# Moving three node stages of a two-layer graph network into the loops beside them

## The chip, the cores and the metric

One core of one Trainium2 chip. The time is the device time of one execution in microseconds (us). TensorE is PE in the profile, its weight loads PEld, VectorE is DVE, ScalarE ACT, GpSimd POOL, and SyncE, which only starts transfers here, SP.

## The reference, cut to what matters

6250 nodes of 256 features, 106,250 edges sorted by their end node (`dst`), all in float32.

```python
h = relu(layernorm(x))
x = x + attention(h, edges)        # 8 heads: q.k over edges, softmax per end node, sum of p*v, @ Wo.T + bo
h = relu(layernorm(x))
x = x + convolution(h, node_vec1, src, dst, edge_attr_4, edge_attr_8)
# convolution: s = h @ sc_w, y = h @ lin1_w (both times node_vec1), edge weights w = silu(es @ fc_w1) @ fc_w2,
# messages from y[src], w and the edge attributes, summed per dst, @ lin2_w, times node_vec1
```

## The kernel before, in words

Five stages follow each other, and each is a block of its own, so the next begins when all engines have left the one before.

1. `nodes_before_attention`. x is loaded in five pieces of ten node tiles (a tile is 128 nodes; there are 50). VectorE first works out tables of the edge lists (`Tables.work_out`), then `row_stats` of all 50 tiles, then one set of scales, and only then ScalarE (`relu`, L314) and TensorE (L341, L350) go through the tiles; VectorE adds the bias (L433) and SyncE stores rows of `kv_table` and `q_table` in DRAM.
2. `attention_edges`. 104 chunks of 1024 edges, in a loop unrolled by four (`walk`). GpSimd fetches the rows of `kv_table` for a chunk with eight indirect transfers (L552) into one of four buffers, which come free with the messages four chunks earlier. VectorE's program for step c: `multiply` and `add_up` (L573, L578) for halves 0 and 1 of chunk c, then `run` (L594, a scan) and `spread` (L600) for chunk c-1, `sums` (L615, into `attn_sum`) for chunk c-2, `messages` (L606) for c-1. TensorE: `sums` (L749), `queries` (L718), `turn_scores` (L731), `turn_sums` (L757), `subtract_top` (L737, L739). ScalarE builds the selection matrices (L653 to L672), takes the exponentials (L676, L680) and copies the partial sums (`keep`, L685). Every `sums` on VectorE begins with a `value_load` of the chunk's first node.
3. `nodes_between`. x is loaded again, GpSimd adds `bo`, and for each tile: turn the sums (L1370), divide (`invert` L1233, `normalise` L1239), turn, times Wo (L1386), add to x (L1245), statistics (L1249, L1253, L1260), root on ScalarE (L1322), relu (L1327), turn, two products (L1404, L1405), and out go a row block of `y_table` and one of `skip_table`. Six tiles are in work at a time.
4. `convolution_edges`. 208 steps of 512 edges. GpSimd makes four indirect transfers a step from `y_table` (L1507), the rest goes into `conv_sum`.
5. `nodes_after`. For each tile ScalarE copies its columns of `conv_sum` (L1988 to L1990), TensorE makes four products of 256 columns (L2002), VectorE adds them to `skip_table`'s rows (L1979), SyncE stores the output.

A wide variant of 2 and 4 is taken where a test on the edge lists (`K.wide`) asks for it. `exists(c)` leaves out the parts of steps at either end.

Of the kernel before, what the change touches and what calls it, by code (L numbers as in the profile page):

```python
# [24 lines left out]
P = 128  # L25
# [26 lines left out]
CONV_NODES = 36  # L52
NEG = -1e30
# [3 lines left out]
def build(nc, a):  # L57

    with ExitStack() as whole:
# [11 lines left out]
        with ExitStack() as zero:  # L71
            tables = Tables(nc, zero, a, K, dst_rows, near_rows, new_rows, win_rows)
            nodes_before_attention(nc, a, K, tables, kv_table, q_table)
        with ExitStack() as one:
            acc = one.enter_context(nc.sbuf_tensor("attn_sum", [P, AGG0, N_PAD], F32))
            signals = AttentionSignals(nc, one)
            places = [one.enter_context(nc.semaphore(n)) for n in ("s_places_in", "s_places")]

            wide = nc.values_load(K.wide[0:1, 0:1], min_val=0, max_val=1)
            with nc.If(wide < 1):  # L80
                attention_edges(nc, a, K, acc, kv_table, q_table, dst_rows, win_rows, s_turn, signals)
            with nc.Else():
                window_places(nc, a, K, 1, "attn", *places)
                attention_edges_wide(nc, a, K, acc, kv_table, q_table, near_rows, new_rows, s_turn, signals, 1, P, 2)
            nodes_between(nc, a, K, acc, y_table, skip_table)
        with ExitStack() as two:
# [4 lines left out]
            with nc.If(wide < 1):  # L91
                convolution_edges(nc, a, K, acc, y_table, s_turn, signals)
            with nc.Else():  # L93
                window_places(nc, a, K, 1, "wide", *places)
                convolution_edges_wide(nc, a, K, acc, y_table, s_turn, signals)
            nodes_after(nc, a, K, acc, skip_table)


class Constants:


    def __init__(self, nc, ctx):
# [6 lines left out]
        self.place = sb("place", [P, AGG0, P])  # L109
# [30 lines left out]
class Tables:  # L140


    def __init__(self, nc, ctx, a, K, dst_rows, near_rows, new_rows, win_rows):
# [15 lines left out]
        self.over = sb("over", [1, 4])  # L159
        self.s_in, self.s_v, self.s_out = (ctx.enter_context(nc.semaphore(n))  # L160
                                           for n in ("s_in", "s_prep", "s_prep_out"))

    def load(self, sp):
        K, a = self.K, self.a
        for dst, src in ((self.ends[:, 0, :], a["first"]), (self.ends[:, 1, :], a["last"]),
                         (self.ends[:, 2, :], a["mid"]),
                         (self.lin_i[:, :], a["dst_line"]), (K.ident[:, :], a["ident"]),
                         (K.iota[:, :], a["iota"].to_broadcast([P, P])), (K.place[:, :, :], a["place"]),
# [13 lines left out]
    def work_out(self, v):  # L182
        K, lin, rel, near, new, span = self.K, self.lin, self.rel, self.near, self.new, self.span
        first, last, mid = (self.ends_f[:, k, :] for k in range(3))
        own = HALO + 1
        step = Count(v, self.s_v)
        v.wait_ge(self.s_in, 16 * 9)
        step(v.tensor_copy(lin[:, :], self.lin_i[:, :]))

        for into, n in ((rel, HALF * P), (near, P)):  # L190
            step(v.tensor_tensor(into[:, :].rearrange("c (t e) -> c t e", e=n),
                                 lin[:, own:own + CHUNK].rearrange("c (t e) -> c t e", e=n),
                                 lin[:, own:own + CHUNK:n].unsqueeze(2).to_broadcast([CHUNKS, CHUNK // n, n]),
                                 ALU.subtract))

        step(v.tensor_tensor(new[:, :], lin[:, 1:own + CHUNK + HALO], lin[:, 0:CHUNK + 2 * HALO], ALU.not_equal))
        step(v.tensor_scalar(new[:, :], new[:, :], NEG, None, ALU.mult))

        step(v.tensor_copy(self.ends_f[:, :, :], self.ends[:, :, :]))
# [5 lines left out]

        step(v.tensor_tensor(self.same[:, 0, 1:], mid[:, :EDGE_TILES - 1], first[:, 1:], ALU.is_equal))
        step(v.tensor_tensor(self.same[:, 1, 1:], last[:, :EDGE_TILES - 1], mid[:, 1:], ALU.is_equal))
        step(v.tensor_reduce(self.over[:, 2:4], self.same[:, :, 1:], AX_X, ALU.max))
        step(v.tensor_tensor(self.over[:, 2:3], self.over[:, 2:3], self.over[:, 3:4], ALU.max))
        step(v.tensor_tensor(K.wide[:, 0:1], self.over[:, 0:1], self.over[:, 2:3], ALU.max))  # L210
        step(v.tensor_copy(K.wide[:, 1:2], self.over[:, 1:2]))
# [26 lines left out]
def window_places(nc, a, K, per, name, s_in, s_v):  # L238

    with ExitStack() as ctx:  # L240
# [4 lines left out]
        def _(sp):  # L245
            places.load(sp)

# [20 lines left out]
class NodePass:  # L268

# [1817 lines left out]
```

## Time and profile before

| | |
|---|---|
| median of 3 runs | 2679.55 us (2677.81 to 2679.70) |
| profiled execution | 2676.98 us, its span 2675.2 us |
| stage 1, to its last addition | 0 to 198.6 us |
| attention, first transfer to last sum | 206.2 to 1300.7 us |
| node stage between, to VectorE's last instruction | 1300.7 to 1485.2 us |
| convolution, from its first gather to its last sum | 1495.9 to 2572.9 us |
| last node stage | 2572.9 to 2675.2 us |

A row of the timeline has the start in us, the length in us, the engine, line and operation, what it writes and reads, and in brackets how long the engine was idle before it and what released it. Rows of stretches give each engine's busy time and its count of instructions, then TensorE's granted clock as a share of full speed (0.50 is 1.2 GHz, 1.00 is 2.4 GHz), the mean busy share of the DMA engines and what they moved.

### The profile page before, as it was taken

What the parts mean: (1) busy time and instruction counts of PE and PEld (TensorE: products, weight loads), DVE (VectorE), ACT (ScalarE), POOL (GpSimd) and SP (SyncE); (2) the same over time, 40 slices, a digit from 0 to 9 for tenths busy, and PEclk for the clock granted to TensorE, in tenths of its full rate; (3) what the DMA queues carried; (4) which work ended last, traced back from release to release, by engine and by line L of the source; (5) the groups of instructions that cost most, each with busy time, mean ns of one, the idle gap of its engine ahead of it and who ended that gap; (6) DMA issues with size and microseconds to landing.
All of it is one profiled execution on the core that took longest, in us unless ns stands there. A gap on an engine that the chain in (4) does not pass through costs nothing. (4 is left out here: it accounts for less than half of the span.)

```text
span 2675.2 us, 58205 instructions
## 1 busy us (share of the span) xinstructions
PE 2204.3 (82%) x13290; PEld 1609.3 (60%) x13290; DVE 2055.3 (77%) x3867; ACT 1500.1 (56%) x5345; POOL 1625.2 (61%) x1673
## 2 busy tenths in 40 slices
PE   1995787878787787878489699999999999999979
PEld 1653444444444444444377477777777777777768
DVE  6336888888888888888477688888888888888842
ACT  0324444444444444444266777777777777777746
POOL 0006777777777777776300577777777777777720
PEclk9996888888888888888699799999999999999989
DMA  5337888878787878787322333333333333333352
GB/s 168 141 141 222 238 240 234 235 228 240 229 239 230 239 230 238 232 236 219 127 79 90 116 106 106 108 107 107 106 107 107 107 107 107 107 107 106 107 160 76
DMA packets 244643, 429.91 MB, mean 161 GB/s; under 512 B 74066, under 2 KB 156754, under 8 KB 244470
## 3 DMA queue, kind: packets, MB, share of 16 engines
q0 software_dynamic: 106496, 327.26, 41.9%
q1 hardware_dynamic: 138102, 102.15, 12.4%
q8 instruction: 15, 0.25, 0.0%
q14 instruction: 30, 0.25, 0.0%
HBM read 388.85 MB, written 40.39 MB: 160 GB/s over the span
## 5 line engine op out<-in xcount | busy, mean ns | idle before, releaser
L552 POOL DMA_INDIRECT kv_f<-kv_table,idx_f x832 | 786.8, 946 | 479.0 <-issue 266.2
L1507 POOL DMA_INDIRECT y_c<-y_table,idx_c x832 | 810.4, 974 | 405.9 <-issue 245.3
L749 PE MATMUL ps_p_f<-msg_f,sel_f 128*64 128x264 f32 x1664 | 469.2, 560 | 206.6 <-DVE msg_f L606 206.6
L1608 ACT ACTIVATE turns_c<-y_c,ea_c 128x64 f32<-128x64 f32 x1664 | 420.0, 335 | 205.9 <-DMA y_c<-y_table,idx_c 205.9
L1674 PE MATMUL ps_c_c<-sel_c,msg_c 128*128 128x144 f32 x1664 | 414.0, 331 | 94.1 <-DVE msg_c L1563 93.9
L749 PEld LDWEIGHTS ps_p_f<-msg_f,sel_f 128*64 128x64 f32 x1664 | 253.8, 202 | 386.5 <-DVE msg_f L606 221.0
L1678 PEld LDWEIGHTS ps_c_c<-sel_c,msg_c 128*128 128x128 f32 x3328 | 448.0, 192 | 0.0
L1678 PE MATMUL ps_c_c<-sel_c,msg_c 128*128 128x36 f32 x3328 | 443.0, 258 | 0.0
L1674 PEld LDWEIGHTS ps_c_c<-sel_c,msg_c 128*128 128x128 f32 x1664 | 252.3, 192 | 176.6 <-issue 168.7
L685 ACT ACTIVATE part_sums_f<-ps_p_f 128x264 f32<-128x264 f32 x104 | 40.7, 391 | 414.0 <-PE ps_p_f L749 414.0
L718 PE MATMUL ps_q_f<-qw_f,selT_f 64*128 64x256 f32 x1664 | 240.1, 408 | 26.8 <-DVE attn_sum L566 19.1
L573 DVE TENSOR_TENSOR prod_f<-kv_f,ps_q_f 128x1024 f32<-128x1024 f32 x208 | 251.8, 1211 | 8.1 <-DMA kv_f<-kv_table,idx_f 8.1
L578 DVE TENSOR_REDUCE score_f<-prod_f 128x32 f32<-128x1024 f32 x208 | 250.1, 1203 | 3.6
L606 DVE TENSOR_TENSOR msg_f<-kv_f,ps_e_f 128x1024 f32<-128x1024 f32 x208 | 243.1, 1207 | 1.5 <-ACT ps_e_f L680 1.5
L1664 PE MATMUL ps_w_c<-fc_c,hid_c 64*128 64x256 f32 x1664 | 237.5, 404 | 0.0
L666 ACT ACTIVATE sel_f<-iota,dst_rel 128x64 f32<-128x64 f32 x832 | 218.2, 334 | 0.0
L718 PEld LDWEIGHTS ps_q_f<-qw_f,selT_f 64*128 64x128 f32 x1664 | 146.1, 189 | 98.7 <-issue 66.9
L1542 DVE TENSOR_TENSOR msg_c<-ps_w_c,y_c 128x768 f32<-128x768 f32 x208 | 196.3, 944 | 2.1 <-PE ps_w_c L1664 2.1
L1618 ACT ACTIVATE ps_sel_c<-iota,dst_rel 128x36 f32<-128x36 f32 x832 | 191.3, 274 | 0.0
L594 DVE TENSOR_TENSOR_SCAN ps_s_f<-win_f,ps_s_f 64x256 f32<-64x256 bf16 x104 | 71.4, 687 | 149.4 <-PE ps_s_f L731 148.3
L1655 PE MATMUL ps_h_c<-es_c,fc_c 128*128 128x256 f32 x416 | 146.9, 435 | 23.2 <-DVE fc_c L1519 17.9
L1664 PEld LDWEIGHTS ps_w_c<-fc_c,hid_c 64*128 64x128 f32 x1664 | 144.3, 187 | 19.4 <-issue 0.7
(128 smaller groups left out, 3090.2 us busy)
## 6 DMA issues: line engine op xcount, KB each, us to landing
rows_f<-dst_rows SPq DMA_DIRECT2D x208, 64.0 KB
qw_f<-q_table SPq DMA_DIRECT2D x208, 64.0 KB
kv_f<-kv_table,idx_f POOLq DMA_INDIRECT x832
y_c<-y_table,idx_c POOLq DMA_INDIRECT x832
kv_table<-o_sb SPq DMA_DIRECT2D x50, 256.0 KB, 2.0
x_sb<-in_x SPq DMA_DIRECT2D x5, 1280.0 KB, 13.2
q_table<-o_sb SPq DMA_DIRECT2D x50, 128.0 KB, 1.9
mid_x<-in_x SPq DMA_DIRECT2D x5, 1280.0 KB, 13.5
```

The source lines that it names most:

```text
L552: gp.indirect_dma_start(kv[:, r, t, :], None, kv_table, bass.IndirectOffsetOnAxis(ap=idx[:, r, t:t + 1].bitcast(U32), axis=0)).then_inc(S. ...
L573: v.tensor_tensor(prod[:, h, :, :].rearrange("p (a t) f -> p a t f", a=2), pairs(kv[:, r, :, 0:EMBED], h), ps_q[h][:, :, :].rearrange("p ( ...
L578: v.tensor_reduce(pairs(slot(r).rearrange("p (t h) -> p t h", h=HEADS), h), prod[:, h, :, :].rearrange("p (a t) (h d) -> p a t h d", a=2, ...
L606: v.tensor_tensor(msg[:, u, t, HEADS:MSG].rearrange("p t (h d) -> p t h d", d=HDIM), kv[:, r, t, EMBED:2 * EMBED].rearrange("p t (h d) -> ...
L666: ins = act.activation(sel[:, u, t, :], K.iota[:, 0:SPAN], ACT.Square, scale=-1.0, bias=K.dst_rel[:, bass.ds(c * TILES + t, 1)])
L718: mm = pe.matmul(ps_q[h][:, a_ * PAIR + t, :], selT[half, r % 2, tile * P:(tile + 1) * P], qw[half, r, :], start=True, stop=True)
L749: mm = pe.matmul(ps_p[h * SPAN:(h + 1) * SPAN, 0:MSG], sel[:, u, h * HALF + t, :], msg[:, u, h * HALF + t, :], start=t == 0, stop=t == HAL ...
L1507: gp.indirect_dma_start(y[:, m, t, :], None, y_table, bass.IndirectOffsetOnAxis(ap=idx[:, m // 2, q:q + 1].bitcast(U32), axis=0)).then_inc ...
L1608: ins = act.activation(turns[:, r % 2, t, k, :], y[:, r, t, (1 + k) * MUL:(2 + k) * MUL], ACT.Copy, scale=ea[:, bass.ds(g * TS + t, 1), k: ...
L1664: mm = pe.matmul(ps_w[u][:, 2 * h + t, :], hid[half, u, t * P:(t + 1) * P], fc2[half, :], start=True, stop=True)
L1674: pe.matmul(ps_a[r % 2][:, 0:4 * W], msg[:, r % 2, t, 2 * P:3 * P], at[:, 0:4, :].rearrange("p k w -> p (k w)"), start=t == 0, stop=t == T ...
L1678: mm = pe.matmul(ps_a[r % 2][:, (4 + m) * W:(5 + m) * W], msg[:, r % 2, t, m * P:(m + 1) * P], at[:, 4, :], start=False, stop=t == TS - 1, ...
```

## The change

- Stage 1 takes the statistics ten tiles at a time, so relu and products of a group start when its own scales are there. The work on tables is cut into pieces between pairs of tiles. GpSimd adds `bo` to x group by group, and SyncE stores it in `skip_table`.
- Stage 3 goes into the attention's loop: from step 12 on, tile n = (c-12)/2 is worked through in steps c and c+1. The even step turns, divides and multiplies by Wo; the odd step has the rest. Six steps follow the loop's end for the last tiles. 49 tiles are done, not 50. All of it uses one bank, `ps_n`; `less` and `p` move into `ps_a`'s bank. TensorE's `turn_scores` and `turn_sums` now stand ahead of both `queries`, and VectorE's two `sums` stand next to each other.
- Stage 5 goes into the convolution's loop, one tile every four steps from step 20 on, the products 128 columns wide in place of 256.
- The test for the wide variants also asks that each tile's edges are done when its turn comes.

```diff
# nodes_before_attention, VectorE
-            for q in range(PIECES):
-                v.wait_ge(s_x[q], 16)
-                with v.Fori(q * n, (q + 1) * n) as i:
-                    N.row_stats(v, i)
-            N.statistics(v, step)
+            v.wait_ge(s_x[0], 16)
+            with v.Fori(0, GROUP) as j:
+                row_stats(j)
+            statistics(0)
+            ...
+            pair(0)
+            tables.lines(v)
+            pair(1)
+            tables.near_lines(v)
+            ...
# the same, SyncE, after the row stores of each group
+                sp.wait_ge(s_biased, q + 1)
+                sp.dma_start(skip_table.rearrange("(i p) f -> p i f", p=P)[:, q * GROUP:(q + 1) * GROUP, :],
+                             x_sb[:, q * GROUP:(q + 1) * GROUP, :]).then_inc(s_kept, 16)
# attention_edges: which tile, and which part (0 in even steps, 1 in odd ones)
+    def tile(c, j, i, part):
+        if not isinstance(c, int):
+            h = j // 2
+            return (2 * i + h - FINISH_CHUNK // 2, h % 2, i - FINISH_CHUNK // 4 + h // 2) if j % 2 == part else None
# SyncE, after every second chunk's loads: store(n, s), fetch(n + 2, s, k + 1)
+            def fetch(n, s, k):
+                if exists(n - 2, FULL_TILES):
+                    sp.wait_ge(N.stored[s], 32 * k)
+                sp.dma_start(x[:, s, :], skip_table[bass.ds(n * P, P), :]).then_inc(N.x[s], 16)
+            def store(n, s):
+                sp.wait_ge(N.y, n + 1)
+                sp.dma_start(y_table[bass.ds(n * P, P), :], y[:, s, :]).then_inc(N.stored[s], 16)
+                sp.wait_ge(N.res, n + 1)
+                sp.dma_start(skip_table[bass.ds(n * P, P), :], x[:, s, :]).then_inc(N.stored[s], 16)
# VectorE, step c
             def chunk(c, j, i):
+                if two:
+                    join(*two)          # add, bn_stats, bn_aggr, two tensor_scalar
                 if now:
                     ...                 # multiply 0, add_up 0, multiply 1
                 if past:
                     run(c - 1, (j - 1) % R, i + (j - 1) // R)
+                if one:
+                    normalise(one[0])   # reciprocal, multiply
+                if two:
+                    node_gain(two[0])   # reciprocal, multiply
                 if older:
                     sums(c - 2, 0)
+                    sums(c - 2, 1)
                 if past:
                     spread(c - 1, (j - 1) % R)
                 if now:
                     add_up(c, 1, r)
-                if older:
-                    sums(c - 2, 1)
                 if past:
                     messages(c - 1, 0, (j - 1) % R, (j - 1) % 2)
                     messages(c - 1, 1, (j - 1) % R, (j - 1) % 2)
+                if two:
+                    residual(two[0], two[1])
# ScalarE, step c
+            def rectify(n, s):
+                act.wait_ge(N.minus, 2 * n + 2)
+                act.activation(root[:, :], root[:, :], ACT.Sqrt).then_inc(N.root, 1)
+                act.activation(spare[:, :], K.part[:, 1:2], ACT.Exp, scale=0.0)
+                ...
+                act.activation(h_n[:, :], x[:, s, :], ACT.Relu, bias=under[:, :]).then_inc(N.h, 1)
             def chunk(c, j, i):
+                if one:
+                    fetch(one[0], c)
                 if exists(c - 1):
                     far(c - 1, (j - 1) % 2, 0)
                 if exists(c - 2):
                     keep(c - 2)
+                if two:
+                    rectify(two[0], two[1])
                 if exists(c - 1):
                     far(c - 1, (j - 1) % 2, 1)
+                if two:
+                    copy_turned(two[0])
+                if exists(c - 1):
                     near(c - 1, (j - 1) % 2)
                     weigh(c - 1, (j - 1) % 2)
+                if one:
+                    copy_mean(one[0])
+                if two:
+                    take(*two)
                 if exists(c + 2):
                     select_turned(c + 2, (j + 2) % R, i + (j + 2) // R)
# TensorE, step c
             def chunk(c, j, i):
                 if exists(c - 2):
                     sums(c - 2, j % 2, 1)
-                if exists(c + 1):
-                    queries(c + 1, 0, (j + 1) % R, i + (j + 1) // R)
                 if exists(c - 1):
                     turn_scores(c - 1, (j - 1) % R, i + (j - 1) // R)
                 if exists(c - 2):
                     turn_sums(c - 2)
+                if one:
+                    turn_raw(one[0])
                 if exists(c + 1):
+                    queries(c + 1, 0, (j + 1) % R, i + (j + 1) // R)
                     queries(c + 1, 1, (j + 1) % R, i + (j + 1) // R)
+                if two:
+                    turn_nodes(two[0])
                 if exists(c - 1):
                     subtract_top(c - 1, (j - 1) % R)
+                if one:
+                    turn_mean(one[0])
+                    attend(one[0])
+                if two:
+                    project(two[0])
+                if exists(c - 1):
                     sums(c - 1, (j - 1) % 2, 0)
# convolution_edges: ScalarE ahead of a step's own work, TensorE behind its sums, VectorE behind its add
+            def take(n, g):             # ScalarE: three copies of a tile's columns of conv_sum
+            def finish(n, u):           # TensorE: four products of 128 columns into ps_c's upper half
+            def finish(n, u):           # VectorE: skip = product * nv + skip
```

## Rows read from the trace of the kernel before

**Rows 1.** Stretches of stage 1, attention, between, convolution, last stage.
```profile
55.00:199.00 144.00, 142.51 (x500) 85.28 (x500) 47.89 (x50) 45.19 (x99) 0.00 (x0) 1.00 0.37 134
...
340.00:700.00 360.00, 287.17 (x1474) 174.75 (x1474) 299.65 (x371) 158.07 (x493) 267.43 (x283) 0.83 0.80 235
...
1321.00:1486.00 165.00, 140.22 (x944) 121.71 (x944) 126.63 (x502) 101.31 (x298) 22.20 (x4) 0.95 0.30 100
...
1560.00:2060.00 500.00, 456.06 (x3342) 375.80 (x3341) 428.40 (x982) 374.91 (x1573) 380.28 (x393) 1.00 0.38 106
...
2573.00:2676.00 103.00, 89.81 (x400) 77.79 (x400) 25.40 (x54) 56.84 (x150) 0.00 (x0) 0.92 0.41 134
```

**Rows 2.** Timeline of one attention step in steady state.
```profile
700.16 2.34 DVE L606 TENSOR_TENSOR msg_f<-kv_f,ps_e_f 128x1024 f32<-128x1024 f32 x2
700.44 0.95 POOL L552 DMA_INDIRECT kv_f<-kv_table,idx_f  x1 [0.30 <-issue]
...
701.42 4.42 PE L749 MATMUL ps_p_f<-msg_f,sel_f 128*64 128x264 f32 x16 [1.99 <-DVE msg_f L606]
...
702.42 1.21 DVE L573 TENSOR_TENSOR prod_f<-kv_f,ps_q_f 128x1024 f32<-128x1024 f32 x1
...
705.88 0.39 ACT L685 ACTIVATE part_sums_f<-ps_p_f 128x264 f32<-128x264 f32 x1 [3.85 <-PE ps_p_f L749]
...
707.39 0.69 DVE L594 TENSOR_TENSOR_SCAN ps_s_f<-win_f,ps_s_f 64x256 f32<-64x256 bf16 x1 [1.39 <-PE ps_s_f L731]
...
708.34 0.28 DVE L615 TENSOR_TENSOR attn_sum<-attn_sum,ps_a_f 88x120 f32 x1 [0.26 <-issue]
...
710.29 2.34 DVE L606 TENSOR_TENSOR msg_f<-kv_f,ps_e_f 128x1024 f32<-128x1024 f32 x2
```

**Rows 3.** Timeline at the attention's end: two sums next to each other.
```profile
1299.55 0.28 DVE L615 TENSOR_TENSOR attn_sum<-attn_sum,ps_a_f 88x120 f32 x1 [5.73 <-PE ps_a_f L757]
1300.38 0.28 DVE L615 TENSOR_TENSOR attn_sum<-attn_sum,ps_a_f 88x120 f32 x1 [0.56 <-DVE attn_sum L615]
```

**Rows 4.** Timeline of the stage between, first tiles.
```profile
1321.01 0.21 DVE L1233 RECIPROCAL mid_inverse<-mid_ps_t 128x8 f32<-128x8 f32 x1 [8.58 <-POOL mid_x L1217]
1321.26 0.42 DVE L1239 TENSOR_TENSOR mid_mean<-mid_ps_t,mid_inverse 128x256 f32<-128x256 f32 x1
...
1325.35 0.42 DVE L1245 TENSOR_TENSOR mid_x<-mid_x,mid_ps_o 128x256 f32<-128x256 f32 x1 [1.78 <-PE mid_ps_o L1386]
...
1326.77 0.14 DVE L1260 TENSOR_SCALAR mid_root<-mid_moments 128x1 f32<-128x1 f32 x1
```

**Rows 5.** Timeline of ScalarE at a table load, convolution's start.
```profile
1505.75 1.28 ACT L1600 ACT_TABLE_LOAD   x1
...
1507.05 0.38 ACT L1600 ACTIVATE hid_c<-ps_h_c 128x256 f32<-128x256 f32 x1
```

**Rows 6.** Stretches of 1 us within one attention step.
```profile
702.00:703.00 1.00, 1.00 (x4) 0.57 (x3) 1.00 (x2) 0.03 (x1) 0.63 (x1) 0.50 0.80 242
...
707.00:708.00 1.00, 1.00 (x10) 0.79 (x10) 0.61 (x1) 0.85 (x2) 0.95 (x1) 1.00 0.95 303
```

**Rows 7.** TensorE's last partial sums, and the clock of that stretch.
```profile
1292.73 5.60 PE L749 MATMUL ps_p_f<-msg_f,sel_f 128*64 128x264 f32 x16 [1.69 <-DVE msg_f L606]
...
1296.00:1298.00 2.00, 2.00 (x8) 0.85 (x4) 0.00 (x0) 0.00 (x0) 0.00 (x0) 0.50 0.00 0
```

**Rows 8.** Timeline of stage 1, and x's pieces to landing.
```profile
26.76 24.45 DVE L294 BATCH_NORM_STATS2 pre_stats<-x_sb  x50 [0.49 <-DVE b_sb L422]
...
54.16 1.09 ACT L314 ACTIVATE pre_h<-x_sb,pre_shift,pre_scale 128x256 f32<-128x256 f32 x2 [0.84 <-DVEq L306]
...
DMA to landing us min/median/max: 6.6/13.4/16.2
```

**Rows 9.** Timeline: VectorE's last instruction of the stage between, and of the convolution.
```profile
1484.19 1.03 DVE L232 TENSOR_TENSOR dst_rel<-dst_t_mid,first_f_mid 128x832 f32<-128x832 int32 x1
...
2572.70 0.18 DVE L1575 TENSOR_TENSOR conv_sum<-conv_sum,ps_c_c 64x36 f32 x1
```

More of the change, by code:

```diff
@@ new lines, in take, with pair @@
+            def take(i):
+                for s in range(2):
+                    v.wait_ge(s_prod[s], i + 1)
+                    v.wait_ge(s_stored[s], 32 * i)
+                    v.tensor_tensor(o_sb[:, s, :], ps_m[s][:, 0:WID], b_sb[:, :], ALU.add).then_inc(s_taken[s], 1)
+            def pair(i):
+                take(i)
+                for s in range(2):
+                    row_stats(2 * i + s + LEAD)
+            v.wait_ge(s_x[0], 16)
+            with v.Fori(0, GROUP) as j:
+                row_stats(j)
@@ L436, in _ @@
-            rounds(v, h, both)
+            v.wait_ge(s_x[1], 16)
+            for j in range(GROUP, LEAD):
+                row_stats(j)
+            pair(0)
+            tables.lines(v)
+            pair(1)
+            tables.near_lines(v)
+            pair(2)
+            tables.new_lines(v)
+            statistics(1)
+            v.wait_ge(s_x[2], 16)
+            pair(3)
+            tables.widths(v)
+            pair(4)
+            tables.steps(v)
+            pair(5)
+            tables.flags(v)
@@ L438, in _, with root @@
+            pair(6)
+            places.work_out(v, CONV_TILES)
+            pair(7)
+            statistics(2)
+            for q in range(2, T // GROUP - 1):
+                v.wait_ge(s_x[q + 1], 16)
+                with v.Fori(5 * q - 2, 5 * q + 3) as i:
+                    pair(i)
+                statistics(q + 1)
+            with v.Fori(H - 7, H) as i:
+                take(i)
         @block.scalar
         def _(act):
-            N.scalar(act)
+            def root(q):
+                at = slice(q * GROUP, (q + 1) * GROUP)
+                act.wait_ge(s_var, q + 1)
+                act.activation(scale[:, at], scale[:, at], ACT.Sqrt).then_inc(s_root, 1)
+                act.wait_ge(s_norm, q + 1)
@@ L442, in _ @@
+            root(0)
+            relu(0, 0)
+            pair(0)
+            with act.Fori(1, 4) as i:
+                pair(i)
+            for q in range(1, T // GROUP):
+                root(q)
+                with act.Fori(5 * q - 1, 5 * q + 4) as i:
+                    pair(i)
+            act.wait_ge(s_turned, T - 2)
+            relu(T - 1, 1)
+            copy(T - 2, 0, H - 1)
+            copy(T - 1, 1, H - 1)
         @block.tensor
         def _(pe):
+            pe.wait_ge(tables.s_in, 16 * 8)
@@ L448, with pair @@
+            def pair(i):
+                for s in range(2):
+                    turn(2 * i + s + 1, 1 - s)
+                    project(2 * i + s, s, i)
+            turn(0, 0)
+            rounds(pe, H - 1, pair)
+            turn(T - 1, 1)
+            project(T - 2, 0, H - 1)
+            project(T - 1, 1, H - 1)
 class AttentionSignals:
```

628 lines of the change are left out of this document (419 added, 209 removed).

## The prediction, made before the changed kernel was run

> **What bounds the kernel now.** I read the page's slices first, then the stretches of each stage, then one attention step instruction by instruction, then the places where stages meet. The reader is to see in the stretches [rows 1] that each stage has another limit. In stage 1 TensorE is busy 142.5 of 144 us. In the attention TensorE (80%) and VectorE (83%) are both busy most of the time. In the stage between, 50 tiles cost 126.6 us of VectorE, 140.2 of TensorE, 101.3 of ScalarE: 2.5, 2.8 and 2.0 us a tile. The last stage is TensorE with 89.8 us for 50 tiles.
>
> In the attention, 283 transfers of GpSimd in 360 us [rows 1] are 35.4 chunks, or 10.15 us a chunk. GpSimd itself could do one in 8 x (0.95 + 0.30) = 10.0 us [rows 2]. In the same step VectorE goes from `messages` at 700.16 to the next at 710.29, 10.13 us, and stands idle 1.39 us of it, waiting for TensorE's turned scores; so its own program is 8.74 us long. TensorE got the first messages at 701.42, needed 4.42 us for the partial sums, then did one `queries` and only then the scores. So two limits lie close together: the loop through VectorE and TensorE at 10.13, and GpSimd's issue at 10.0. In the convolution 393 transfers in 500 us [rows 1] are 5.09 us a step, near GpSimd's 4 x 1.25 = 5.0, while VectorE is busy only 428 us. That stage goes at the pace of the gathers and has room.
>
> The stages around the two loops are in the open: nothing of the loops runs in them.
>
> **The sum, stage by stage, against the profiled execution's 2677.0 us.** The median of the runs is 2.6 us above it, which I add at the end.
>
> *Stage 1: -24.* Today relu begins at 54.16, after 50 statistics (24.45 us, or 0.49 each) and the tables [rows 8]. The first piece of x can be there 6.6 us after its start (the shortest of five landings), ten statistics take 4.9, the scales 2.9 as today (51.2 to 54.1), scaling the weights 0.8. Then TensorE starts at about 16: 38 earlier. Its 2.85 us a tile stays. I take off 14: some 2 at the start, where the second piece is awaited, some 6 for four pieces of `skip_table` (1280 KB each, 6.6 us alone) that lie in front of the row stores which free `o_sb`, and 6 at the end, where the last of them can only start behind the last row stores. The work on tables on VectorE is hidden: a pair of tiles is 5.7 us on TensorE, and two additions and two statistics are 2.9. If no store delays anything the gain is 36, if each delays by its whole length 10.
>
> *The attention's start: +2*, four more transfers on SyncE ahead of the first index list, at the 0.4 to 0.5 us that each issue takes.
>
> *Steps with a tile: +139.* These are 92 steps (12 to 103). I add up VectorE's program for an even and an odd step. Base: 8.74. The two `sums` come together. The end of the trace has exactly this pair [rows 3]: 0.83 us from one start to the next, although the first is busy for 0.28. I read it as the register load of the second, which nothing long covers any more; beside `run` the same load makes 0.95 from start to start (707.39 to 708.34, rows 2). At its old place, behind `add_up`, the second `sums` cost some 0.1, so the base becomes 9.5. Even step: `normalise` is 0.25 to its second instruction [rows 4] and then 0.9 to `sums`, whose register load starts afresh, in place of the 0.2 left after `run`: +0.93. Odd step: `join` is 1.42 from the first start to the last [rows 4] and 0.13 more, 1.55; `node_gain` by the same reckoning 0.98; `residual` 0.5 (an instruction of 256 columns like the two of 0.42). Pair: 19.0 + 0.93 + 1.55 + 0.98 + 0.5 = 22.96. I add 0.3 for waits and get 23.3 us for two chunks, 11.65 for one, against 10.14: 1.51 x 92 = 139.
>
> The other engines under that. TensorE gets 2.8 us a pair more on top of 2 x 8.1: 19 of 23.3. `turn_scores` ahead of `queries` takes away 1.1 us of the 1.39 that VectorE waits; VectorE has its own work to do until then (6.4 us after `messages` started, scores at 1.3 + 4.4 + 0.5 = 6.2), so this wait is gone, and what is late next is VectorE itself. ScalarE in the odd step: `keep` waits for the partial sums, 5.7 us into the step [rows 2]. Behind it come two table loads of 1.28 [rows 5], the root, the empty exponential and relu (0.2, 0.2, 0.5), then `far` 1.05, a copy 0.4, `near` 0.63, and only then `weigh`, which frees `messages`: it ends at about 12.4, and VectorE gets there at 12.0. That is the 0.3. SyncE waits some 2 us for a store every second chunk, and behind that wait stand the next chunk's index list and rows. GpSimd needs the list only when the messages four chunks back have freed a buffer, so nothing is late. GpSimd waits for VectorE and has 20.0 of 23.3. The first 12 steps lose a little of their 1.39: -1, as 10.0 is the floor.
>
> Bounds for a step with a tile: by busy time alone VectorE has 299.7 / 35.5 + 2.5 / 2 = 9.7, under GpSimd's 10.0, so 10.1 at the least and +0. If TensorE's sums run at half clock throughout, 5.60 us [rows 7] in place of 4.42, and the ScalarE chain is late by as much, it is 12.65 and +231. I take 11.65 because the pair of sums is a row of this very code.
>
> *Between: -155.* From 1300.7 to VectorE's last instruction at 1485.2 [rows 3, 9] are 184.5 us that go, with the second load of x. Left are the last tiles. Two come after all chunks, and nothing overlaps them: 2.5 + 2.8 + 2.0 of work, 2.6 of table loads, and a dozen handovers of 0.15 make 12 each, 24; tile 46 beside the two draining steps adds 5. 184.5 - 29 = 155.
>
> *Convolution: +1.5* for three more loads ahead of its first index list. The tiles in the loop cost ScalarE 56.8 / 50 = 1.14 us, TensorE 1.8 at most, VectorE 0.5 in four steps of 20.4 [rows 1]. What hides ScalarE's part is its wait for the gathered rows: 374.9 busy of 500, and the copies stand just where it waits. TensorE is busy 91%, 18.6 of 20.4: the products halve in width, and about 1 fits. If it does not, each of 47 tiles costs 0.5 to 1, 24 to 47 us in all.
>
> *Last stage: -94.* 2572.9 [rows 9] to 2675.2 is 102.3. The last tile's copies, products, the wait for its row of `skip_table` behind the previous store, and the store are 8.5.
>
> Sum: 2677.0 - 24 + 2 - 1 + 139 - 155 + 1.5 - 94 = 2545.5, and with the offset **2548**.
>
> **A rule weighed.** Around the convolution's table load [rows 5] the load takes 1.28 and the next instruction starts 0.02 us after it; the one before ended at its start. The Trainium skill ("ScalarE: Activation LUTs", What ACT_TABLE_LOAD costs) gives a switch of sets 1.28 us of load and 1.38 more of draining. No such drain is in this trace. By the Trainium skill, an odd step's chain on ScalarE would be 2.8 longer and the whole would come to 2548 + 49 x 2.8 = 2685, an estimate from that page.
>
> **The rivals.** *The node work fits into the idle time.* For it: busy time alone says so, and the 1.39 us wait goes. Against it: VectorE's program runs in order, and start-to-start times are longer than busy times wherever a short instruction waits for another or for a register. The time would be 2548 - 139 = 2409, or with half the extra 2480. Chance 0.17.
>
> *TensorE at half clock sets the step.* In a step today it is 0.50 at 702, behind the idle 1.99, and 1.00 again at 707 [rows 2, 6]; after the last chunks it stays at 0.50 [rows 7]. In an odd step TensorE waits for ScalarE before `turn_nodes` and `project`, so there are more gaps. Then partial sums last 5.6 and the scores come 1.5 later in an even step, and `keep` and all behind it 1.2 later in an odd one: some 2.2 a pair, 2548 + 46 x 2.2 = 2649. Against it: the longest gap may well be shorter than today's, since `attend` now stands right ahead of the sums. Chance 0.12.
>
> *Slower than before: ScalarE's chain between `keep` and `weigh`.* One place, `rectify` in the odd step. It decides from the point where the chain ends 2.9 us after VectorE wants it, so that a pair costs more than 26.2 (2548 + 46 x 2.9 = 2681). From rows it has 0.4 of that, since loads are 1.28. It would need each load to hold ScalarE 1.3 us longer than its 1.28, and the one load in the rows does not [rows 5]. Chance 0.05, 2681. That the Trainium skill's page on ScalarE (section as above) counts a drain of this size is the reason that I give it a chance at all.
>
> *The wide variant is taken.* The new test fails only if a chunk starts before its tile's end; the edge lists of the reference give at least 100 nodes of margin at each place. Not counted.
>
> My own case has 0.66, and its own range is 2505 to 2595: a pair between 22.4 and 24.3 us is -41 to +46.
>
> **The range.** It takes in my case, the upper part of the fitting one and the lower part of the clock one: 2478 to 2622. By about 0.2%, or 5 us, is what a measurement of this kernel can tell from no change. Faster holds all but the rival on ScalarE's chain: 0.95; same 0.01; slower 0.04.
>
> **What the profile after would show.** TensorE's first product at about 16 us in place of 55. `messages` to `messages` about 11.1 in even and 12.1 in odd steps; two L615 rows 0.8 apart in each; VectorE without a wait for the scores; ScalarE's two table loads of 1.28 each odd step. GpSimd in the attention with a wait for `messages` at each chunk. 25 to 30 us between the last chunk's sums and the convolution's start. The convolution at 5.1 us a step as before. I am wrong if sums next to each other are cheap inside the loop, if TensorE's clock changes, or if the convolution's steps with a tile are longer.

## The result, and the profile after

| | median | runs |
|---|---|---|
| before | 2679.62 us | 2677.81 to 2679.98, 4 runs |
| after | 2631.47 us | 2629.67 to 2640.35, 4 runs |

The ratio is 0.983, with a 95% interval of 0.9818 to 0.9842: faster by 1.7%, clear of the noise, where 2548 us (2478 to 2622) was forecast. The profiled execution took 2629.9 us, its span is 2628.1 us. By stages, each counted from the start of its first instruction to the start of its last, and in us of the profiled execution:

| | before | after | change | forecast |
|---|---|---|---|---|
| start to first transfer of the attention | 206.2 | 184.8 | -21.4 | -22 |
| first transfer to last attention sum | 1094.2 | 1198.0 | +103.8 | +138 |
| last attention sum to the convolution's first transfer | 195.5 | 47.1 | -148.4 | -153.5 |
| convolution, first transfer to last add | 1076.8 | 1187.4 | **+110.6** | 0 (24 to 47 as a bound) |
| last add to the end | 102.5 | 10.8 | -91.7 | -94 |

The five differences add up to -47.1, which is the difference of the spans. One stage carries the miss.

The stretches of the kernel after, in the same columns as [rows 1]: stage 1, attention, the tiles behind the attention, convolution, the end.

```profile
16.00:171.00 155.00, 145.79 (x500) 86.16 (x498) 84.91 (x151) 45.24 (x102) 28.04 (x5) 0.99 0.57 198
700.00:1060.00 360.00, 274.39 (x1640) 183.91 (x1636) 307.03 (x491) 215.94 (x584) 238.90 (x254) 0.95 0.79 228
1383.00:1420.00 37.00, 14.76 (x48) 9.88 (x48) 5.92 (x22) 11.71 (x21) 0.00 (x0) 0.51 0.08 26
1540.00:2040.00 500.00, 459.31 (x3176) 384.93 (x3177) 388.35 (x908) 361.32 (x1475) 349.81 (x361) 0.93 0.39 110
2587.00:2628.00 41.00, 29.99 (x140) 26.66 (x138) 17.33 (x43) 13.47 (x55) 1.46 (x2) 0.56 0.10 26
```

In the convolution GpSimd issued 361 transfers in 500 us where it had issued 393 [rows 1]: 5.54 us a step in place of 5.09. VectorE is less busy than before (388 against 428 us), ScalarE too (361 against 375) although it has the copies to do. TensorE's share has hardly changed (459 against 456). So no engine has become full: they wait for each other. The granted clock is 0.93 where it was 1.00.

Who waits, in the convolution from 1540 to 2400 us of the kernel after (in each row: waiting engine and line, what released it, us in total, times, longest):

```profile
ACT hid_c L1927 <- PE ps_h_c L1994: 128.9, 113, 5.2
ACT ps_sel_c L1945 <- DVE sel_c L1849: 57.5, 95, 1.1
ACT own_c L1961 <- DVE conv_sum L1891: 35.9, 37, 1.2
...
DVE dot_c L1871 <- ACT turns_c L1935: 95.3, 55, 3.8
...
POOL y_c L1818 <- DVE msg_c L1879: 82.8, 47, 4.9
```

Read from below: GpSimd, which set the pace before, waits for VectorE's messages; VectorE waits for ScalarE's turned rows (L1935, the eight activations of `project_others`); and ScalarE's copy of the tile (L1961) waits for VectorE's add. One step with a tile shows the order. ScalarE:

```profile
1899.99 0.38 ACT L1927 ACTIVATE hid_c<-ps_h_c 128x256 f32<-128x256 f32 x1 [0.75 <-PE ps_h_c L1994]
1901.50 0.52 ACT L1961 ACTIVATE own_c<-conv_sum 128x384 f32 x1 [1.12 <-DVE conv_sum L1891]
1902.05 0.31 ACT L1962 ACTIVATE own_c<-conv_sum 64x128 f32 x1
1902.38 0.31 ACT L1963 ACTIVATE own_c<-conv_sum 64x128 f32 x1
1902.71 2.02 ACT L1935 ACTIVATE turns_c<-y_c,ea_c 128x64 f32<-128x64 f32 x8
```

VectorE, and GpSimd behind it:

```profile
1904.83 0.43 DVE L1871 TENSOR_TENSOR dot_c<-turns_c 128x256 f32<-128x256 f32 x1 [1.67 <-ACT turns_c L1935]
```

```profile
1907.45 0.95 POOL L1818 DMA_INDIRECT y_c<-y_table,idx_c  x1 [1.37 <-DVE msg_c L1879]
```

ScalarE is free at 1900.4 and stands 1.12 us for the add; the copies then hold it until 1902.7, and the activations on the gathered rows begin 2.3 us after it was free. With the convolution of before it waits about 1.06 us there for the rows themselves (experiment 1), so about 1.2 of the 2.3 are lateness, and they go through VectorE to GpSimd. The starts of VectorE's add (L1891) are 4.8 to 5.2 us apart in the steps without a tile and 6.7 in the one with: 21.7 us for four steps, where four took 20.4.

Counted from the first to the 206th of these adds, the loop took 1042.2 us before and takes 1150.1 now, 107.8 more. The 47 tiles at 1.34 us each make 63 of that. The other 44 stand at nine places: eight times such a group of four steps takes 25.8 to 26.0 us, and once two neighbours take 26.5 and 27.6. They come at regular distances, mostly every fifth group. The rest of the stage's 110.6 comes at its two ends. TensorE's clock in 2-us stretches behind the step above, which is one of the nine:

```profile
1906.00:1908.00 2.00, 1.22 (x11) 1.23 (x11) 1.32 (x6) 2.00 (x9) 0.63 (x2) 1.00 0.22 66
1908.00:1910.00 2.00, 2.00 (x16) 2.00 (x15) 2.00 (x4) 0.86 (x5) 1.39 (x3) 0.79 0.30 76
1910.00:1912.00 2.00, 2.00 (x9) 1.19 (x9) 1.92 (x5) 1.04 (x6) 1.70 (x2) 0.50 0.38 115
...
1922.00:1924.00 2.00, 2.00 (x17) 2.00 (x16) 0.00 (x0) 2.00 (x10) 1.13 (x2) 0.80 0.31 100
```

TensorE waits 0.97 us for the late messages, until 1906.8, falls to 1.2 GHz in the stretch from 1908, and leaves it in the one from 1922, some 13.6 us later. The four steps meanwhile last 5.2, 6.3, 7.7 and 6.7 us.

### The profile page after: what moved, and what is told of

Its sections match the earlier page's. It is cut to its first block and busy times, and to the rows that moved or that the text cites. A ratio compares the mean times of both kernels' runs of the same rounds, so it can differ in the third digit from the quotient of the medians.

```text
span 2628.1 us, 57225 instructions
## 1 busy us (share of the span) xinstructions
PE 2143.4 (82%) x13263; PEld 1604.0 (61%) x13263; DVE 2035.0 (77%) x3897; ACT 1631.5 (62%) x5487; POOL 1627.2 (62%) x1673
## 5 line engine op out<-in xcount | busy, mean ns | idle before, releaser
L2015 PE MATMUL ps_c_c<-sel_c,msg_c 128*128 128x144 f32 x1664 | 431.5, 343 | 91.8 <-DVE msg_c L1879 90.9
L2019 PEld LDWEIGHTS ps_c_c<-sel_c,msg_c 128*128 128x128 f32 x3328 | 479.9, 204 | 0.0
L2019 PE MATMUL ps_c_c<-sel_c,msg_c 128*128 128x36 f32 x3328 | 469.3, 268 | 0.0
L1935 ACT ACTIVATE turns_c<-y_c,ea_c 128x64 f32<-128x64 f32 x1664 | 418.8, 336 | 25.2 <-DMA y_c<-y_table,idx_c 12.1
L1002 PE MATMUL ps_p_f<-msg_f,sel_f 128*64 128x264 f32 x1664 | 359.2, 431 | 57.6 <-DVE msg_f L765 57.6
L2015 PEld LDWEIGHTS ps_c_c<-sel_c,msg_c 128*128 128x128 f32 x1664 | 271.2, 202 | 166.5 <-issue 147.2
L1002 PEld LDWEIGHTS ps_p_f<-msg_f,sel_f 128*64 128x64 f32 x1664 | 200.7, 152 | 197.5 <-DVE msg_f L765 82.6
L2003 PE MATMUL ps_w_c<-fc_c,hid_c 64*128 64x256 f32 x1664 | 257.8, 432 | 0.0
L765 DVE TENSOR_TENSOR msg_f<-kv_f,ps_a_f 128x1024 f32<-128x1024 f32 x208 | 243.0, 1206 | 10.9 <-ACT ps_a_f L886 10.7
L969 PEld LDWEIGHTS ps_q_f<-qw_f,selT_f 64*128 64x128 f32 x1664 | 166.7, 204 | 63.0 <-DVE attn_sum L725 23.5
L1927 ACT ACTIVATE hid_c<-ps_h_c 128x256 f32<-128x256 f32 x208 | 79.7, 383 | 165.1 <-PE ps_h_c L1994 164.9
L1871 DVE TENSOR_TENSOR dot_c<-turns_c 128x256 f32<-128x256 f32 x208 | 86.5, 416 | 116.3 <-ACT turns_c L1935 116.3
```

The lines of the kernel that those rows point to most:

```text
L765: v.tensor_tensor(msg[:, u, t, HEADS:MSG].rearrange("p t (h d) -> p t h d", d=HDIM), kv[:, r, t, EMBED:2 * EMBED].rearrange("p t (h d) -> ...
L969: mm = pe.matmul(ps_q[h][:, a_ * PAIR + t, :], selT[half, r % 2, tile * P:(tile + 1) * P], qw[half, r, :], start=True, stop=True)
L1002: mm = pe.matmul(ps_p[h * SPAN:(h + 1) * SPAN, 0:MSG], sel[:, u, h * HALF + t, :], msg[:, u, h * HALF + t, :], start=t == 0, stop=t == HAL ...
L1935: ins = act.activation(turns[:, r % 2, t, k, :], y[:, r, t, (1 + k) * MUL:(2 + k) * MUL], ACT.Copy, scale=ea[:, bass.ds(g * TS + t, 1), k: ...
L2003: mm = pe.matmul(ps_w[u][:, 2 * h + t, :], hid[half, u, t * P:(t + 1) * P], fc2[half, :], start=True, stop=True)
L2015: pe.matmul(ps_a[r % 2][:, 0:4 * W], msg[:, r % 2, t, 2 * P:3 * P], at[:, 0:4, :].rearrange("p k w -> p (k w)"), start=t == 0, stop=t == T ...
```

## The experiments

Theory A: the place of ScalarE's copies lengthens the steps with a tile, and the clock falls behind the gap that this leaves on TensorE. Rival B: TensorE's extra products and its clock by itself. Rival C: VectorE's wait for the product and its `finish`, or SyncE's transfers. All times are medians; ratios are to the kernel before, run on the same chip. Not all experiments ran on one chip, and the median of the kernel before lay between 2677.0 and 2680.5 us; a difference of a few us between two experiments is therefore not told apart from the chips.

**1. The convolution as before, its last node stage behind it.** The functions `convolution_edges` and `nodes_after` of the kernel before, in the kernel after.

> The convolution's loop as in the kernel before, with the last node stage behind it; all else as in the kernel after. Theory A (the tiles in the loop lengthen the convolution, nothing else does): from the first gather to the last add 1077 again in place of 1188, the last stage about 102 in place of 11, in all about 2631 - 111 + 92 = 2612, a little FASTER than the kernel after. Rival (the convolution is slower because of what comes ahead of it, its start, the shorter list of rows or the clock): the convolution stays over 1150 and the whole is about 2631 + 92 = 2720, slower than before.

2606.2 us, ratio 0.9734 (0.9718 to 0.9750). First transfer to last add: 1429.6 to 2509.8, 1080 us. ScalarE's wait for the gathered rows, from 1540 to 2400:

```profile
ACT turns_c L1879 <- DMA y_c<-y_table,idx_c: 178.7, 168, 1.5
```

It is 1.06 us a step (178.7 in 168), and this is the room in question. What comes ahead of the convolution does not slow it (1080 us, against 1076.8 in the kernel before), and taking the third part of the change back is worth 25 us. Moving the stage into the loop, as it was done, cost 111 and gave 92.

**2. The copies at the end of the step, TensorE's product and VectorE's `finish` one step later.**

```diff
 # ScalarE, step
-                if n is not None:
-                    take(n, g)
                 if exists(g, STEPS):
                     project_others(g, j % U, i + j // U)
 ...
                     silu(g + 2, j % 2)
+                if n is not None:
+                    take(n, g)
 ...
 # TensorE and VectorE: n = late(g, ...), which is tile(g - 1, ...), in place of tile(g, ...)
```

> ScalarE's copies of a tile stand at the end of the step, behind the SiLU and ahead of the next step's gathered rows, and TensorE's product and VectorE's finish one step later; the same work otherwise. Theory A (the place of the copies makes the step late: they wait for the add of the step before and push the eight activations behind them): four steps take 20.3 to 20.6 us in place of 21.7, the waits of GpSimd for messages fall from 97 us to under 30 in 1047, the groups of 25.9 us are gone, the convolution is about 1085 to 1100, in all about 2525 to 2550. Rival B (TensorE's extra products and its clock): four steps 21.7 and 25.9 as in the kernel after, 2630. Rival C (VectorE's wait for the product and its finish): four steps above 21, GpSimd still waits for messages, above 2590.

2524.0 us, ratio 0.9422 (0.9407 to 0.9438), 107.5 less than the kernel after with the same work in it. Transfers and clock in the same 500 us, and the waits from 1540 to 2400:

```profile
1540.00:2040.00 500.00, 471.40 (x3511) 394.94 (x3510) 427.06 (x1003) 399.24 (x1637) 380.49 (x393) 1.00 0.43 119
```

```profile
POOL y_c L1824 <- DVE msg_c L1885: 1.5, 5, 0.3
...
DVE dot_c L1877 <- ACT turns_c L1941: 20.1, 45, 0.5
```

There are 393 transfers again, the clock is 1.00, GpSimd's wait for messages has gone from 82.8 to 1.5 us. Four steps take 20.45. The products, the `finish` and the transfers are all still there, so their work is not the cause; that they stand a step later is left open here, and experiments 3 and 5, which leave them in place, settle it against B and C. The copy no longer waits, since the add it needs is a step old:

```profile
1609.41 0.38 ACT L1933 ACTIVATE hid_c<-ps_h_c 128x256 f32<-128x256 f32 x1 [0.53 <-PE ps_h_c L2000]
1609.69 0.52 ACT L1967 ACTIVATE own_c<-conv_sum 128x384 f32 x1
...
1610.89 2.02 ACT L1941 ACTIVATE turns_c<-y_c,ea_c 128x64 f32<-128x64 f32 x8
```

**3. No copies in the loop.** Only the first tile's are made, and TensorE's product does not wait for the others; products, `finish` and transfers stay at their places. The kernel so leaves the convolution's sums of all other tiles out of the output.

> Leaves ScalarE's copies out for all tiles but the first and the last ones behind the loop keep none either, so the output is wrong for the other tiles; TensorE's products, VectorE's finish and SyncE's loads and stores stay. Theory A: four steps 20.3 to 20.5, no step at half clock, about 2520 to 2535, some 10 less than with the copies put earlier. Rivals B and C: above 2590, since what they name is still there.

2532.4 us, ratio 0.9455 (0.9439 to 0.9471). Again GpSimd hardly waits for messages (0.6 us), with the clock at 1.00. So the copies at the end of the step are as good as none. It is 8 us more than experiment 2, though, where 10 less was expected: GpSimd's transfers themselves are longer.

```profile
L1818 POOL DMA_INDIRECT y_c<-y_table,idx_c x832 | 825.7, 992 | 341.6 <-issue 246.3 <-DMA idx_c<-in_src_line 94.7 <-DVE msg_c L1879 0.6
```

992 ns each, against 978 in experiment 2: 832 x 0.014 is 12 us. Why they differ from kernel to kernel I did not find.

**4. Two products more in TensorE's gap.** The kernel after, and in the step behind a tile's, ahead of TensorE's wait for the messages:

```diff
-                pe.wait_ge(S.msg, g + 1)
                 if exists(g - 2, STEPS):
                     pe.wait_ge(S.sum, 3 * (g - 1))
+                for k in range(2 if more else 0):
+                    pe.matmul(ps_a[r % 2][:, EMBED:512], fc1[:, :], fc2[:, :], start=True, stop=True)
+                pe.wait_ge(S.msg, g + 1)
```

> The kernel after with two products more (128 x 128 by 256 columns, into columns that no one reads) that TensorE works through in the step behind a tile's, ahead of its wait for the messages, where it stands idle about 1 us now. If the groups of 25.9 us come from TensorE's clock falling behind this gap (theory A's second half), the granted clock stays at 1.00, all groups of four steps take 21.7 us, and the whole is about 2631 - 50 = 2580. If the clock falls for another reason, or the long groups have another cause than the clock, they stay and the whole is 2625 to 2640. The 1.4 us a tile that ScalarE's copies cost stay in both cases.

2580.7 us, ratio 0.9645 (0.9628 to 0.9662), which is 50.8 less: work that no one needs makes the kernel faster. 2580 was expected; that it came so close is luck, since runs of one kernel lie some us apart. The clock is 1.00 in the whole stretch, with 376 transfers in 500 us, and the late steps are still late (four steps take 21.7 us, everywhere now, and GpSimd waits 39.6 us for messages, 31 times):

```profile
1540.00:2040.00 500.00, 469.06 (x3409) 389.88 (x3408) 404.01 (x946) 379.76 (x1548) 364.97 (x376) 1.00 0.41 114
```

So of the 107 us that the place of the copies costs, about half is the lateness and half is TensorE's clock behind it. It fits the count of the adds, 63 and 44.

**5. The copies behind the eight activations, in the same step.**

```diff
-                if n is not None:
-                    take(n, g)
                 if exists(g, STEPS):
                     project_others(g, j % U, i + j // U)
+                if n is not None:
+                    take(n, g)
```

> The kernel after with ScalarE's three copies behind its eight activations on the gathered rows, in the same step, in place of ahead of them. Theory A (the copies make the activations late, VectorE then waits for them): VectorE's wait for the activations goes from 112 us to under 30, and what is late next is TensorE's product, which waits for the copies some 1 us longer and holds the products of the next weights: four steps 20.5 to 21.5, in all 2540 to 2600. If the copies cost the same wherever they stand in the step: 2625 to 2640.

2515.1 us, ratio 0.9401 (0.9385 to 0.9418): two lines exchanged, 116.4 us. Better than expected. TensorE's product does wait for the copies, but short:

```profile
1605.48 0.51 ACT L1961 ACTIVATE own_c<-conv_sum 128x384 f32 x1
...
1606.71 1.16 PE L2029 MATMUL ps_c_c<-w_fin_c,own_c 128*128 128x128 f32 x8 [0.28 <-ACT own_c L1963]
...
PE ps_c_c L2029 <- ACT own_c L1963: 13.0, 43, 1.4
```

13 us in 43 tiles, where I had expected 1 us each: while TensorE still works at the sums of the step before, the copies are done. The longest of four steps is 5.5 us, as in experiment 2. The kernel is 9 us under experiment 2. GpSimd's transfers are 966 ns each in this trace and 978 in that, which is 10 us over 832; but the two ran on different chips, and the intervals of their ratios overlap.

**6 to 8. The copies made twice, once into a spare tile, at each of the three places.**

```diff
+                act.activation(twin[:, 0:3, :], acc[:, 0:3, nodes], ACT.Copy)
+                act.activation(twin[MUL:P, 3, :], acc[MUL:P, 3, nodes], ACT.Copy)
+                act.activation(twin[0:MUL, 3, :], acc[MUL:P, 4, nodes], ACT.Copy)
                 act.activation(own[:, 0:3, :], acc[:, 0:3, nodes], ACT.Copy).then_inc(S.own, 1)
```

> The kernel after with each tile's three copies made twice (once into a spare tile), at their place ahead of the activations. Theory A (work at this place goes straight into the step): each of the 47 tiles in the loop costs its 1.14 us again, +50 to +60 and perhaps more steps at half clock, 2680 to 2740. If ScalarE had room there: 2630 to 2640.

> The same doubling at the place behind the activations. Theory A: ScalarE has room in the step (376 busy of 500 before the copies), so most of it is hidden; TensorE's product waits 1.1 us longer and TensorE is busy 479 of 500, so it may show: 2515 to 2560, against 2515 with single copies. If the work of the copies costs wherever it stands: 2565 to 2580.

> The doubling at the third place, the end of the step before, where TensorE's product comes a step later and no one waits for the copies. Refined theory A (not the work of the copies costs, but who waits behind them: ahead of the activations VectorE through the dot product, behind them VectorE and TensorE through the product of the tile; 65 us and 93 us for the doubling at those two places): here nearly nothing, 2524 to 2545. If ScalarE has run out of time altogether (399 busy of 500, and 12 more by the doubling): 2570 or more, as at the other places.

| place | copies once | copies twice | ratio of the twofold one | more |
|---|---|---|---|---|
| ahead of the activations | 2631.5 | 2696.1 | 1.0052 (1.0036 to 1.0068) | 64.6 |
| behind them | 2515.1 | 2608.5 | 0.9732 (0.9717 to 0.9747) | 93.4 |
| end of the step before | 2524.0 | 2591.3 | 0.9672 (0.9656 to 0.9688) | 67.3 |

The first came as expected, the other two did not: I had taken ScalarE to have room left at both, and it has none for a second set. Part of each increase is TensorE's clock again. The same 500 us, in the order of the table:

```profile
1540.00:2040.00 500.00, 451.94 (x2872) 380.57 (x2869) 352.42 (x819) 348.85 (x1399) 313.44 (x326) 0.86 0.34 99
1540.00:2040.00 500.00, 453.48 (x3216) 377.74 (x3212) 392.85 (x920) 388.89 (x1568) 352.06 (x366) 0.96 0.39 111
1540.00:2040.00 500.00, 455.36 (x3258) 379.06 (x3259) 394.42 (x927) 395.62 (x1586) 356.53 (x369) 0.97 0.40 112
```

What the last two places wait for (waits from 1540 to 2400 us, twice behind, then twice in the step before):

```profile
DVE conv_sum L1888 <- PE ps_c_c L2033: 74.7, 39, 3.3
...
PE ps_c_c L2033 <- ACT own_c L1967: 57.4, 39, 2.5
```

```profile
DVE dot_c L1878 <- ACT turns_c L1942: 76.8, 45, 5.0
```

Behind the activations, TensorE's product now waits for the copies, and VectorE, whose program lets the product finish before it adds, waits for TensorE. At the end of the step before, the activations of the next step are late, as they are in the kernel after, and four steps take nearly the same time, 21.6 us against 21.7. That gives the size of the room. One set of copies takes 1.2 us from start to the next instruction (1609.69 to 1610.89 above), two sets 2.4. In the kernel after it is the wait of 1.12 and one set: 2.3. Both are over the 1.06 us of room by 1.2 to 1.4, and four steps are longer by 1.2 to 1.3. One set without the wait just about fits.

This last run also limits what experiment 4 says. TensorE waits 0.96 to 0.99 us behind nearly every tile here too, as it does in the kernel after, yet the clock falls at two places of the loop and not at nine; from 1660 to 2270 us, 28 such waits, it stays at 1.00. Such a gap can bring the clock down, but something besides its length decides.

**9. The attention's two sums apart.** `less` and `p` lie in the bank of the turned scores (`ps_s`), TensorE's first subtraction waits for `top` in place of the second sum, and VectorE's second `sums` stands behind `add_up(c, 1)` as in the kernel before.

```diff
-        less = ps_a[:, AGG0 * P:AGG0 * P + COLS]
-        p = ps_a[:, AGG0 * P + COLS:512].rearrange("p (t h) -> p t h", h=HEADS)
+        less = ps_s[:, AGG0 * P:AGG0 * P + COLS]
+        p = ps_s[:, AGG0 * P + COLS:512].rearrange("p (t h) -> p t h", h=HEADS)
 ...
 # TensorE, subtract_top
-                if exists(c - 1):
-                    pe.wait_ge(S.sum, 2 * c)
+                pe.wait_ge(S.top, c + 1)
                 pe.matmul(less, K.ident[:, :], slot(r), start=True, stop=False)
-                pe.wait_ge(S.top, c + 1)
 # VectorE, chunk
                     sums(c - 2, 0)
-                    sums(c - 2, 1)
 ...
                     add_up(c, 1, r)
+                if older:
+                    sums(c - 2, 1)
```

> In the attention loop the differences and exponentials lie in the bank of the turned scores, so that VectorE's second sum can stand behind the second addition again, away from the first, and TensorE's first subtraction waits for the running maximum. Theory A (two sums next to each other cost 0.8 us a step because the second's register load is uncovered): a pair of chunks takes 21.3 to 21.8 us in place of 22.7, the attention loop is 40 to 60 us shorter, in all 2570 to 2590; the convolution is unchanged. Rival (another engine is as late: ScalarE's chain in the odd step or GpSimd at 20.0 a pair): under 15 us gained.

2572.5 us, ratio 0.9620 (0.9598 to 0.9642), 59.0 less than the kernel after. The pair of sums in the kernel after, and the same pair with the edit:

```profile
700.23 0.28 DVE L774 TENSOR_TENSOR attn_sum<-attn_sum,ps_a_f 88x120 f32 x1 [0.76 <-issue]
701.15 0.28 DVE L774 TENSOR_TENSOR attn_sum<-attn_sum,ps_a_f 88x120 f32 x1 [0.64 <-DVE attn_sum L774]
```

```profile
700.73 0.28 DVE L774 TENSOR_TENSOR attn_sum<-attn_sum,ps_a_f 88x120 f32 x1 [0.75 <-issue]
702.50 0.26 DVE L774 TENSOR_TENSOR attn_sum<-attn_sum,ps_a_f 88x120 f32 x1
```

Behind the long reduction the second sum starts without a gap; next to the first it has one of 0.64 us. 59 us over 92 steps with a tile are 0.64 us each. That the two figures agree is in part chance: experiment 10 shows that the edit also costs something elsewhere.

**10. The same bank, the sums together.**

> As the run with the attention's sums apart, but with the two sums together as in the kernel after: only the bank of the differences, and with it TensorE's wait, are changed. Theory A (the 58 us that run gained come from the sums standing apart): 2620 to 2635, no gain. Rival (they come from TensorE no longer waiting for the second sum ahead of its first subtraction): 2570 to 2585.

2654.8 us, ratio 0.9922 (0.9898 to 0.9947). I had expected no gain, 2620 to 2635; it is 23 us slower than the kernel after. The bank and TensorE's later subtraction cost 23 us by themselves (by which wait was not followed up), and the sums apart are worth 82 us on top of that. The gain of experiment 9 is all in the order of VectorE's program. What the order alone would be worth in the old bank was not measured.

**11 and 12. Both corrections together**, with the copies in the step before, and with the copies behind the activations.

> Both corrections in one kernel: ScalarE's copies of a tile at the end of the step before, and the attention's two sums apart. They lie in different stages, so the gains should add: 2631 - 107 - 59 = 2465, with 2450 to 2480 as the range; over 2490 the one would spoil the other.

> Both corrections with the better place for the copies, behind the activations in the same step: 2515 - 59 = 2456, range 2445 to 2470.

2463.8 us, ratio 0.9210 (0.9193 to 0.9227), and 2459.8 us, ratio 0.9182 (0.9169 to 0.9194). The gains add, since they lie in different stages. This is the whole change with two orders set right: 8.2% under the kernel before, where the change as it was made gives 1.7%. The 4 us between the two are not told apart: the intervals overlap.

## Why the prediction missed

The direction and four of five stages were right, the time was 83.5 us too low and outside the range.

- *Stage 1, -24, and the attention's start, +2.* Right: -21.4. TensorE's first product stands at 15.58, "about 16" was said.
- *Steps with a tile, +139.* The reasons were right and the size was 34 us too large: the loop grew by 103.8 us. From the start of one scan (`run`) to the next a step with a tile takes 11.38 us on average, forecast 11.65. The same steps took 10.22 before, not 10.14; even [rows 1] give 10.18, since 283 transfers in 360 us are not 10.15 a chunk. And the first twelve steps gave back 4 us, not 1. So 92 x (11.38 - 10.22) - 4 = 103. Within a pair, the added instructions take 3.7 us where 3.96 was said, and the 0.3 for waits hardly came: VectorE's messages wait for ScalarE 1.6 us in 32 steps. Against that the pair of sums, read off [rows 3] as 0.83, is 0.92 to 0.95 in the loop. TensorE's clock, which I had left alone, went from 0.83 [rows 1] to 0.95 in this stage: the opposite of the rival that gave TensorE's clock the steps. Its sums take 3.1 to 3.7 us where I had kept 4.42, which is the likely reason why ScalarE was not late; no run shows that by itself. Experiments 9 and 10 put 82 us on the order of the sums (59 with what the other bank costs); the forecast had 0.76 a step for it, 70 in all. So the largest single item of the +139 was about right.
- *ScalarE's chain.* The rival that made the kernel slower than before didn't happen. The two table loads of an odd step follow with almost no gap, 49 pairs:

```profile
L907 ACT ACT_TABLE_LOAD x49 | 62.9, 1283 | 0.9
L908 ACT ACT_TABLE_LOAD x49 | 62.9, 1283 | 0.8
```

  The mean is 1283 ns, and all idle time in front of them is 1.7 us. The Trainium skill ("ScalarE: Activation LUTs", What ACT_TABLE_LOAD costs) adds a drain of 1.38 us to each switch. This trace has none, as [rows 5] had none.
- *Between, -155, and the convolution's start, +1.5.* -148.4. The last tiles run at half clock (0.51 in the stretch at 1383), 13.3 us each where 12 was said (TensorE's first product of one tile at 1387.32, of the next at 1400.62). And ScalarE's first instruction of the next block starts 5.2 us after the last store was issued, where it was 2.3 before. The sign "25 to 30 us between the last chunk's sums and the convolution's start" did not fit the forecast's own sum, which leaves 195.5 - 153.5 = 42; it was 47.1.
- *Convolution.* This is the step that failed: "What hides ScalarE's part is its wait for the gathered rows: 374.9 busy of 500, and the copies stand just where it waits." The room was read rightly, the copies don't use it. They begin with a wait of their own, for VectorE's add of the step before, and it ends 1.12 us after ScalarE is free, when the room is over. What was costed was an instruction's length, not when it may start. The bound of 24 to 47 was taken for TensorE and knew only busy time; it left out both this wait and the clock. Experiment 2 takes both away (same work, no wait, 107 us less), experiment 4 the clock alone (51 less), and the doubling in the step before shows that the wait of 1.12 us at this place costs as much as 1.2 us of work. I had put the clock down as a rival for the attention alone; it came true in the stage that had stood at 1.00. The add of the last step waits 7.15 us, 2.06 of them for a tile's product at half clock, since VectorE's program lets that product finish before it adds; the rest are the step's own sums, at half clock too.

```profile
2616.73 0.23 DVE L1887 TENSOR_TENSOR conv_sum<-conv_sum,ps_c_c 128x72 f32 x1 [7.15 <-PE ps_c_c L2029]
```

- *Last stage, -94.* -91.7.

In sum against the forecast: +0.6, -34, +5, +110.6 and +2, together 84 for the span. The 34 too many in the attention hid as much of the convolution's miss; that is luck, without it the forecast would have been 118 us off.

Still open: why the transfers of GpSimd differ between kernels by up to 26 ns each (966 to 992), and what decides whether a gap on TensorE brings the clock down. In the kernel after each late step leaves TensorE idle for 0.97 to 1.00 us at full clock, and about every fifth is followed by a fall; with the copies twice in the step before, two in the whole loop are. Where the longest regular gap was 0.73 to 0.82 us (experiments 4 and 2) there was none.

## What to carry to other kernels

Idle time of an engine can take in moved work only if that work may start when the idle time does: for each moved instruction find what it waits for, when that is done in the step, and who needs the instructions queued behind it. If its input comes late, put it behind the urgent ones or take it a step later; here two lines exchanged were worth 4.4%. And a small delay that leaves TensorE idle for a microsecond can cost nearly as much again through its clock: 44 to 51 us beside 63 here, though only some 16 in the kernel with the copies twice in the step before, with the same gap. In a stage that stands at full clock, give a late step a second price as the upper bound.

## What the runs showed of the hardware

- An idle time of 0.97 to 1.00 us on TensorE, in a stage where it is busy 92% of the time, was followed, after about every fifth such gap, by 1.2 GHz for some 13.6 us. Two needless products in that gap (1.03 us busy) kept 2.4 GHz through the whole loop. In the last of the doubled kernels the same gap was followed by a fall at two places only.
- In the attention the opposite: with the node products among the others, and in a new order, the granted clock went from 0.83 to 0.95, and TensorE's idle time just ahead of the partial sums fell from 207 to 58 us in all. The clock went to 0.98 where the steps became shorter (experiment 9). Which of the edits did it was not tested.
- Two short VectorE instructions with a register load between them start 0.92 to 0.95 us apart, with 0.64 to 0.68 idle; behind an instruction of 1.2 us no idle time is seen.
